# Box stage of a gated cross-attention kernel: order of the turned rows, queue of the small loads, place of the first normalization

### Which function is being tuned?

```python
def box_relational_embedding(boxes, dim_g=16):
    ...
    delta_x = jnp.log(jnp.clip(jnp.abs((cx - jnp.swapaxes(cx, 1, 2)) / w), 0.001, None))
    delta_y = jnp.log(jnp.clip(jnp.abs((cy - jnp.swapaxes(cy, 1, 2)) / h), 0.001, None))
    delta_w = jnp.log(w / jnp.swapaxes(w, 1, 2))
    delta_h = jnp.log(h / jnp.swapaxes(h, 1, 2))
    ...
    return jnp.concatenate([jnp.sin(mul), jnp.cos(mul)], axis=-1)
...
emb = box_relational_embedding(boxes)
g = jax.nn.relu(jnp.einsum('bnmd,hd->bhnm', emb, Wg) + bg[None, :, None, None])
q = (queries @ Wq.T + bq).reshape(b, nq, H, D_K).transpose(0, 2, 1, 3)
k = (keys @ Wk.T + bk).reshape(b, nk, H, D_K).transpose(0, 2, 1, 3)
v = (values @ Wv.T + bv).reshape(b, nk, H, D_V).transpose(0, 2, 1, 3)
a = jnp.einsum('bhqd,bhkd->bhqk', q, k) / jnp.sqrt(jnp.float32(D_K))
mn = jax.nn.softmax(jnp.log(jnp.clip(g, 1e-06, None)) + a, axis=-1)
out = jnp.einsum('bhqk,bhkd->bqhd', mn, v).reshape(b, nq, H * D_V)
...
x = x + jnp.tanh(g_xattn[0]) * xattn(_layernorm(x, axis=-1), ctx, ctx, boxes, ...)
x = x + jnp.tanh(g_ffn[0]) * ffn(_layernorm(x, axis=-1), ...)     # 8 experts, top 2
```

### What was edited?

The keys' terms z and the centres are turned, copied out and stored first, and the 16 bank loads of y come after them. The 16 small loads of `bx_att` are issued by GpSimd instead of ScalarE, the sizes wait for the boxes alone and no longer for the rows of weights and bias, and the arithmetic on `bx_att` goes to the end of VectorE's part. ScalarE makes the high parts of the three weights after z and the centres. The layer norm of the first sequence (statistics, square root, scaling) moves from the start of `project` into VectorE's and ScalarE's loops over y.

```diff
--- before.py
+++ after.py
@@ -86,8 +86,11 @@
         self.bq, self.bk = m.sb("bq", [P, PAIRS]), m.sb("bk", [P, PAIRS])
         self.xt, self.ct = m.sb("xt", [P, NB, D]), m.sb("ct", [P, KD, S])
         self.w_in = [m.sem(f"w{n}_in") for n in "qkv"]
+        self.stats, self.mv = m.sb("stats", [P, NB, 6]), m.sb("mv", [P, NB, 2])
+        self.sd, self.rstd, self.eps = m.sb("sd", [P, NB]), m.sb("rstd", [P, NB]), m.sb("eps", [P, 1])
         self.w_high, self.w_ready, self.b_in, self.x_in, self.c_in = (
             m.sem(n) for n in ("w_high", "w_ready", "b_in", "x_in", "c_in"))
+        self.stat, self.scaled, self.normed = (m.sem(n) for n in ("stat", "scaled", "normed"))
 
 
 def box_terms(nc, boxes, wg_rows, bg_row, y_dram, z_dram, c_dram, centre, inv_size, ahead, x, ctx_t, wq, wk, wv, bq, bk):
@@ -123,22 +126,28 @@
         crow = zc[C_AT:C_AT + 2, :]
         psy = [m.ps(f"psy{i}", [P, 512]) for i in range(BANKS)]
 
-        loaded, loaded_att, ident_done = m.sem("loaded"), m.sem("loaded_att"), m.sem("ident_done")
+        loaded, rows_in, loaded_att, ident_done = m.sem("loaded"), m.sem("rows_in"), m.sem("loaded_att"), m.sem("ident_done")
         step, logs, sines = m.sem("step"), m.sem("logs"), m.sem("sines")
         turned, moved, row_moved = m.sem("turned"), m.sem("moved"), m.sem("row_moved")
         row_stored = [[m.sem(f"row{part}_stored{i}") for i in range(2)] for part in ("hi", "lo")]
         row_low, z_stored, zlow_stored = m.sem("row_low"), m.sem("z_stored"), m.sem("zlow_stored")
         NY, NZ = NT // 2, NT * P // 512
 
+        Y0 = 2 * NZ
+
         def place(part, i):
 
-            if i < NY:
-                g, t = divmod(2 * i, GT)
+            if i >= Y0:
+                g, t = divmod(2 * (i - Y0), GT)
                 return row[part][g % 2][:, t:t + 2].rearrange("p t e n -> p (t e n)")
-            return zrow[part][:, (i - NY) * 512:(i - NY + 1) * 512]
+            return zrow[part][:, i * 512:(i + 1) * 512]
 
         def bank(i):
-            return psy[i % BANKS][0:HALF if i < NY else SEP, :]
+            return psy[i % BANKS][0:HALF if i >= Y0 else SEP, :]
+
+        def lows(i):
+
+            return i + 1 if i < NZ else NZ + max(i - Y0 + 1, 0)
 
         block = ctx.enter_context(nc.Block())
 
@@ -151,23 +160,23 @@
         @block.sync
         def _(sp):
             sp.dma_start(bx[:], boxes.rearrange("(t p) c -> p t c", p=P)).then_inc(loaded, 16)
-            sp.dma_start(wgb[:], wg_rows.partition_broadcast(P)).then_inc(loaded, 16)
-            sp.dma_start(y[:, 0, SEP - 1, :], bg_row.partition_broadcast(P)).then_inc(loaded, 16)
+            sp.dma_start(wgb[:], wg_rows.partition_broadcast(P)).then_inc(rows_in, 16)
+            sp.dma_start(y[:, 0, SEP - 1, :], bg_row.partition_broadcast(P)).then_inc(rows_in, 16)
             for stage, w, arrived in zip(ahead.stages, (wq, wk, wv), ahead.w_in):
                 sp.dma_start(stage[:], w.rearrange("(k p) n -> p k n", p=P)).then_inc(arrived, 16)
+            sp.dma_start(ahead.xt[:], x[0:S, :].rearrange("(t p) d -> p t d", p=P)).then_inc(ahead.x_in, 16)
             sp.dma_start(ahead.bq[:], bq).then_inc(ahead.b_in, 16)
             sp.dma_start(ahead.bk[:], bk).then_inc(ahead.b_in, 16)
-            sp.dma_start(ahead.xt[:], x[0:S, :].rearrange("(t p) d -> p t d", p=P)).then_inc(ahead.x_in, 16)
             sp.dma_start(ahead.ct[:], ctx_t[:, 0:S].rearrange("(k p) s -> p k s", p=P)).then_inc(ahead.c_in, 16)
 
-            for g in range(NT // GT):
-                sp.wait_ge(row_moved, GT // 2 * (g + 1))
-                for stack in (0, 1):
-                    store_rows(sp, g, 0, stack)
-            sp.wait_ge(row_moved, NY + 2 * NZ)
+            sp.wait_ge(row_moved, Y0)
             sp.dma_start(c_dram.rearrange("c b m -> c (b m)"), crow).then_inc(z_stored, 16)
             for stack in (0, 2):
                 sp.dma_start(z_dram[stack].rearrange("k b m -> k (b m)"), zrow[0].bitcast(F32)).then_inc(z_stored, 16)
+            for g in range(NT // GT):
+                sp.wait_ge(row_moved, Y0 + GT // 2 * (g + 1))
+                for stack in (0, 1):
+                    store_rows(sp, g, 0, stack)
             for i in range(2):
                 sp.wait_ge(row_stored[0][i], 64 * (NT // GT // 2))
             sp.wait_ge(z_stored, 48)
@@ -175,6 +184,13 @@
         @block.gpsimd
         def _(pool):
             make_identity(nc, pool, ident, ident_done)
+            order = boxes.rearrange("(t e g q) c -> g e q t c", e=2, g=8, q=8)
+            for g in range(8):
+                for e in range(2):
+                    at = 16 * g + 8 * e
+                    pool.dma_start(bx_att[at:at + 8], order[g, e]).then_inc(loaded_att, 16)
+            pool.wait_ge(row_low, NZ)
+            pool.dma_start(z_dram[1].rearrange("k b m -> k (b m)"), zrow[1].bitcast(F32)).then_inc(zlow_stored, 16)
 
             pool.wait_ge(moved, 2)
             for g in range(NT // GT):
@@ -182,10 +198,8 @@
                     pool.wait_ge(ahead.w_high, g + 2)
                     nc.gpsimd.tensor_tensor(ahead.w[g + 1][1][:], ahead.stages[g + 1][:], ahead.w[g + 1][0][:].bitcast(F32), ALU.subtract
                                             ).then_inc(ahead.w_ready, 1)
-                pool.wait_ge(row_low, GT // 2 * (g + 1))
+                pool.wait_ge(row_low, NZ + GT // 2 * (g + 1))
                 store_rows(pool, g, 1, 2)
-            pool.wait_ge(row_low, NY + NZ)
-            pool.dma_start(z_dram[1].rearrange("k b m -> k (b m)"), zrow[1].bitcast(F32)).then_inc(zlow_stored, 16)
             for i in range(2):
                 pool.wait_ge(row_stored[1][i], 32 * (NT // GT // 2))
             pool.wait_ge(zlow_stored, 16)
@@ -200,15 +214,18 @@
                 ins.then_inc(step, 1)
                 dve.wait_ge(step, count[0])
 
+            def low(i):
+                dve.wait_ge(row_moved, i + 1)
+                nc.vector.tensor_tensor(place(1, i), bank(i), place(0, i).bitcast(F32), ALU.subtract).then_inc(row_low, 1)
+
             nc.vector.memset(halfpi[:], HALF_PI)
+            nc.vector.memset(ahead.eps[:], EPS)
             nc.vector.memset(z[:, :, SEP - 1:SEP], 1.0)
-            dve.wait_ge(loaded, 48)
+            dve.wait_ge(loaded, 16)
             link(nc.vector.tensor_tensor(size[:], bx[:, :, 2:4], bx[:, :, 0:2], ALU.subtract))
             link(nc.vector.tensor_scalar(size[:], size[:], 1.0, None, ALU.add))
             link(nc.vector.tensor_tensor(mid[:], bx[:, :, 0:2], bx[:, :, 2:4], ALU.add))
             link(nc.vector.tensor_scalar(mid[:], mid[:], 0.5, None, ALU.mult))
-            nc.vector.tensor_copy(y[:, 1:NT, SEP - 1, :],
-                                  y[:, 0, SEP - 1, :].unsqueeze(1).to_broadcast([P, NT - 1, H]))
             dve.wait_ge(logs, 1)
             for f in range(2):
                 link(nc.vector.tensor_scalar(turn[:, :, f:4:2], lg[:], 100.0 * FREQ[f] / TWO_PI, None, ALU.mult))
@@ -217,7 +234,10 @@
             link(nc.vector.tensor_tensor(frac[:], turn[:], whole[:], ALU.subtract))
             link(nc.vector.tensor_single_scalar(mag[:].bitcast(I32), frac[:].bitcast(I32), 0x7FFFFFFF, op=ALU.bitwise_and))
             dve.wait_ge(sines, 2)
-            nc.vector.tensor_copy(z[:, :, 0:8], sc[:].rearrange("p t s k -> p t (s k)"))
+            link(nc.vector.tensor_copy(z[:, :, 0:8], sc[:].rearrange("p t s k -> p t (s k)")))
+            dve.wait_ge(rows_in, 32)
+            nc.vector.tensor_copy(y[:, 1:NT, SEP - 1, :],
+                                  y[:, 0, SEP - 1, :].unsqueeze(1).to_broadcast([P, NT - 1, H]))
 
             def times(out, part, s, w):
 
@@ -233,15 +253,24 @@
                 times(tmp[:], part, 0, 4)
                 link(nc.vector.tensor_tensor(y[:, part, 4:8, :], y[:, part, 4:8, :], tmp[:], ALU.subtract))
                 dve.sem_inc(moved, 1)
-            dve.wait_ge(loaded_att, 256)
-            link(nc.vector.tensor_tensor(size_att[:], bx_att[:, :, 2:4], bx_att[:, :, 0:2], ALU.subtract))
-            link(nc.vector.tensor_scalar(size_att[:], size_att[:], 1.0, None, ALU.add))
-            nc.vector.reciprocal(inv_size[:], size_att[:])
-            link(nc.vector.tensor_tensor(centre[:], bx_att[:, :, 0:2], bx_att[:, :, 2:4], ALU.add))
-            nc.vector.tensor_scalar(centre[:], centre[:], 0.5, None, ALU.mult)
-
-            for i in range(NY + NZ):
-                if i == NY // 2:
+                if part.start == 0:
+                    for i in range(NZ):
+                        low(i)
+            dve.wait_ge(ahead.x_in, 16)
+            for t in range(NB):
+                nc.vector.bn_stats(ahead.stats[:, t, :], ahead.xt[:, t, :]).then_inc(ahead.stat, 1)
+            dve.wait_ge(ahead.stat, NB)
+            for t in range(NB):
+                nc.vector.bn_aggr(ahead.mv[:, t, :], ahead.stats[:, t, :]).then_inc(ahead.stat, 1)
+            for i in range(Y0, Y0 + NY):
+                if i == Y0 + NY // 4:
+                    dve.wait_ge(ahead.scaled, 1)
```

(89 more changed lines are left out.)

### What does the profiler show before the change?

The page is one execution under the profiler, slowest core; times in us unless marked ns, Lnnn a source line. Parts: engine busy times, 40 slices in busy tenths (PEclk is TensorE's granted clock), DMA queues, the critical chain, the costliest instruction groups (busy, mean ns, idle before and its releaser), DMA issues. The chain is left out here.

```text
span 2335.2 us, 44298 instructions
## 1 busy us (share of the span) xinstructions
PE 2105.3 (90%) x16782; PEld 1618.2 (69%) x16782; DVE 1819.3 (78%) x2682; ACT 1309.8 (56%) x1582; POOL 779.1 (33%) x907
## 2 busy tenths in 40 slices
PE   1599999967999999999999999999599399999998
PEld 1366666646666766776766766766377299999998
DVE  5488888866989988888998879898465378888876
ACT  3233333337766767666666656664155266666664
POOL 2222222222333334333343323341136424443344
PEclk9799999988999999999999999999699699999999
DMA  5434434337666666656666656664211568888884
GB/s 141 111 128 153 153 127 171 137 121 192 168 156 169 153 170 162 161 150 169 154 172 168 159 137 170 154 172 102 91 52 64 174 206 233 237 237 237 227 236 122
DMA packets 372315, 373.46 MB, mean 160 GB/s; under 512 B 75963, under 2 KB 335803, under 8 KB 372091
## 3 DMA queue, kind: packets, MB, share of 16 engines
q1 hardware_dynamic: 344568, 349.48, 53.4%
q0 software_dynamic: 22240, 20.21, 4.2%
q10 hardware_dynamic: 5312, 1.12, 0.3%
HBM read 221.23 MB, written 83.40 MB: 130 GB/s over the span
## 5 line engine op out<-in xcount | busy, mean ns | idle before, releaser
L934 ACT ACTIVATE att_prob<-att_ps_s 128x1024 f32<-128x1024 f32 x256 | 255.5, 1023 | 345.3 <-PE att_ps_s L1155 184.3
L1029 DVE SCALAR_TENSOR_TENSOR att_prob<-att_ps_g,att_prob 128x512 f32<-128x512 f32 x512 | 328.5, 682 | 135.5 <-PE att_ps_g L1175 133.0
L470 DVE TENSOR_REDUCE prj_top<-prj_ps_s 128x2 f32<-128x1024 f32 x256 | 300.6, 1217 | 74.1 <-PE prj_ps_s L582 74.0
L1189 PE MATMUL att_ps_v<-att_prob,att_v 128*64 128x256 f32 x2048 | 281.6, 396 | 3.7 <-DVE att_acc L1038 3.7
L865 POOL TENSOR_TENSOR att_dist<-att_cm,centre 128x256 f32<-128x256 f32 x128 | 88.8, 712 | 583.6 <-DVE att_turn L1016 334.1
L1175 PEld LDWEIGHTS att_ps_g<-att_wide,att_raw 64*128 64x128 f32 x4096 | 271.5, 189 | 17.1
L1175 PE MATMUL att_ps_g<-att_wide,att_raw 64*128 64x128 f32 x4096 | 272.1, 273 | 0.0
L1155 PE MATMUL att_ps_s<-att_q,att_k 64*128 64x256 f32 x2048 | 266.2, 379 | 0.0
L1050 DVE TENSOR_TENSOR att_prob<-att_prob 128x1024 f32<-128x1024 f32 x192 | 244.2, 1272 | 0.0
L1155 PEld LDWEIGHTS att_ps_s<-att_q,att_k 64*128 64x128 f32 x2048 | 196.5, 188 | 24.7
L1189 PEld LDWEIGHTS att_ps_v<-att_prob,att_v 128*64 128x64 f32 x2048 | 125.6, 137 | 75.5 <-DVE att_acc L1038 4.9
(11 more groups left out here) (301 smaller groups left out, 5507.9 us busy)
## 6 DMA issues: line engine op xcount, KB each, us to landing
att_raw<-att_feat SPq DMA_DIRECT2D x512, 128.0 KB, 3.3
first_w<-in_w SPq DMA_DIRECT2D x40, 1024.0 KB, 5.9
ex_w<-in_w SPq DMA_DIRECT2D x38, 1024.0 KB, 5.9
att_k<-k_rows SPq DMA_DIRECT2D x64, 512.0 KB, 6.2
att_v<-v_rows SPq DMA_DIRECT2D x64, 512.0 KB, 5.7
q_rows<-prj_q_full SPq DMA_DIRECT2D x32, 512.0 KB, 2.7
k_rows<-prj_k_full SPq DMA_DIRECT2D x32, 512.0 KB, 3.5
v_rows<-prj_v_full SPq DMA_DIRECT2D x32, 512.0 KB, 4.4
```

Of the source, the lines that this page charges most:

```text
L470: nc.vector.tensor_reduce(top[s.i][:, t, 2 * s.j:2 * s.j + 2], ps_s[t % 2][:], op=ALU.max, axis=AX).then_inc(max_done, 1)
L934: nc.scalar.activation(out, ps_s[q % 2][:].rearrange("p e (a s) -> p e a s", a=2), ACT.Exp).then_inc(exp_done, 1)
L1029: nc.vector.scalar_tensor_tensor(out=p, in0=ps_g[:, e, :].rearrange("p (h n) -> p h n", h=H), scalar=GEO_MIN, in1=p, op0=ALU.max, op1=ALU. ...
L1189: last = nc.tensor.matmul(ps_v[64 * e:64 * e + 64, a, :], v_sb[u.i][:, DK * h:DK * h + DK], prob[u.p][:, h, :], start=True, stop=True)
```

### How long did it take before?

| | us |
|---|---|
| time, median of 3 runs (lowest, highest) | 2338.86 (2327.72, 2341.66) |
| profiled execution, its own time | 2336.93 |
| span of the profile | 2335.2 |
| PE busy over the span | 2105.3 (90%) |
| DVE busy | 1819.3 (78%) |
| ACT busy | 1309.8 (56%) |
| POOL busy | 779.1 (33%) |
| first instruction of `project` on VectorE (L443) | 86.75 |
| first matmul of the first projection (L573) | 98.51 |

### Faster or slower?

Change in run time: -1.1%.

| | before | after |
|---|---|---|
| kernel, median of 4 runs each (lowest, highest), us | 2337.86 (2327.72, 2341.66) | 2311.70 (2304.68, 2312.14) |
| profiled execution, its own time | 2336.93 | 2304.68 |
| span of the profile | 2335.2 | 2303.1 |
| first high store of y issued | 38.05 | 34.48 |
| next block begins (first instruction on GpSimd) | 86.68 | 74.00 |

The ratio is 0.9889, 95% interval 0.9867 to 0.9912: 1.1% faster, 26 us by the medians. The prediction was 2319 us within 2309 to 2330.

What follows compares the result with a forecast made beforehand. The sines' wait for ScalarE's small loads, then the y store stream, were taken to bind the first 98 us. Savings of 13 us (box stage) and 6.8 us (layer norm) gave 2338.9 - 20 = 2319 us, range 2309 to 2330.

Steps and rivals of the forecast that it cites:

- the two terms: Box stage ending at 73.5 instead of 86.7 us, 13 us saved; layer norm out of the projection's start, 6.8 us saved.
- The front: Start of the box stage: sines wait for ScalarE issuing small loads until 22.0 us; moving these brings them about 13 us forward.
- The start of the y stores and their length: Box stage: first high store of y at 36.5 us, last landing at 73, with 7.1 MB taking 36 us.
- The assumed rate: Stream of y rows in the box stage: 7.1 MB of stores at 195 GB/s, 36 us.
- the sum: Box stage: first high store at 36.5 us, 36 us of y stores, last landing at 73, end at 73.5.
- The tail: End of the box stage: z and centre stores, issued at 77.3 us, delayed the next block to 86.7; now under other work.
- The layer norm: Start of the projection: first transposes came after 7.5 us behind the norm, now 0.7 us behind the identity; 6.8 us saved.
- The rival: Box stage: GpSimd's subtractions hold VectorE's statistics and scaling, y stream starts behind 50 us; 2343 us, no separate chance given.
- The later stages: Everything after the first 98 us: work unchanged, so an earlier saving passes to the end one for one.

Runs made afterwards that it cites:

- second pair: Kernels before and after, both unchanged, run and profiled again: 2333.5 us before, 2313.8 us after, ratio 0.9924.

### Why was the prediction right, and where its terms were off?

The main cause of the gain is the shorter way to the first matmul of the projection, 98.51 to 79.15 us, 19.4 us in the two profiles and 20.0 in a second pair. The prediction had put 20 us there: 13 from an earlier end of the box stage and 6.8 from the layer norm. Measured were 12.7 and 6.7. Of the 12.7 us, 10.1 come from taking the 16 small loads off ScalarE's sequencer. The total of the two terms held, the split inside the box stage did not.

**The front.** The prediction held that ScalarE's sequencer, busy with 16 small loads, kept the sines waiting, and that moving the loads brings them 13 us forward. They came 16.2 us earlier (25.17 to 8.99), because the sizes also no longer wait for the rows of weights and bias and begin 4.35 us earlier (10.52 to 6.17). This front was the largest cause within the stage: with only the loads moved and the sizes waiting for the boxes alone, the kernel before ended the stage at 76.6 instead of 86.7 us and took 0.9948 of its time (0.9930 to 0.9966); with the loads put back on ScalarE the changed kernel ended the stage at 89.9 instead of 74.0 us and took 2327.0 us. In the former the first y store was set by the landing of the weights and no longer by the sines: ScalarE waited 5.98, 4.30 and 1.38 us for the three weights that it copies ahead of y.

**The start of the y stores and their length.** Predicted were a first store at 36.5 us, a last landing at 73 and the stage's end at 73.5. The first store came at 34.48, the last landing at about 73.6 and the stage's end at 74.0. So from first store to end it took 39.5 us, not 37: the start was put 2 us too late and the length 2.5 us too short, and the two errors nearly cancelled, which is luck. The assumed rate was not the error. From 35.75 to 71.5 us the transfers moved 192 GB/s in the mean, against 195 assumed, and ScalarE's waits of 9.0 and 9.4 us for stored buffers show that they set the pace. What the sum hardly counted are the ends of the stream. Read in slices of 2.75 us, they are 1.3 us from the first issue to the full rate, and 2.5 us from 71.5 us to the stage's end, where the slice has 58 GB/s; the sum had 0.5 us for both. In four profiles of kernels that store z and the centres first, the stretch from first store to end took 38.8 to 41.4 us.

**The tail.** Before, the stores of z and the centres came behind the y stream. The prediction let their new place carry almost all of the stage's gain, since it saw the first y store come only 1.5 us earlier. The runs split the 12.7 us otherwise. The loads' move, with the sizes' shorter wait, brings the first y store from 38.05 to 28.93 us (9.1 us) and trims the way behind it by 1.0; the new order puts the first y store back to 34.48 (5.6 us lost) and removes the tail (8.1 us; with only these stores put last again the changed kernel ended the stage at 82.12 instead of 74.00 us): 9.1 + 1.0 - 5.6 + 8.1 = 12.6. So the new order is worth 2.6 us net, and only once the front is early. With the loads on ScalarE, the new order ended the stage 3.2 us later than the old one.

**The layer norm.** Predicted 6.8 us, measured 6.7 us in the profiles and 7.0 with the norm put back alone. The rival, that GpSimd's subtractions would hold VectorE's scaling and so the stage, was right in the hold and wrong in the price: the four scalings took 6.60 us beside GpSimd's subtraction and 3.40 us in the projection, but with the norm back in the projection the stage still ended at 74.3 us. The wait for the square root held the first y store for 1.5 us, and that did not reach the end either. The rival's 2343 us did not follow from its own condition: with a y stream from 50 us and the prediction's other terms the stage ends at about 87 us and the 6.8 us are still saved, which is 2332 us. With the loads back on ScalarE the first y store did come at 50.34 us, and the kernel took 2327.0 us. The page "SBUF — State Buffer" of the Trainium skill, section "Who interferes with whom", says that VectorE's tensor_scalar and GpSimd can exclude each other for a whole instruction. The trace agrees: the scaling of 8 bias columns took 4.47 us beside GpSimd's subtraction before and 0.16 us after, where GpSimd was free:

```profile
51.80 6.65 POOL L183 TENSOR_TENSOR prj_wv_lo<-prj_stage_v,prj_wv_hi 128x2048 fp32r<-128x2048 f32 x1
...
54.01 4.47 DVE L251 TENSOR_SCALAR prj_bq<-prj_bq 128x8 f32<-128x8 f32 x1
```

```profile
37.54 4.50 POOL L199 TENSOR_TENSOR prj_wv_lo<-prj_stage_v,prj_wv_hi 128x2048 fp32r<-128x2048 f32 x1
...
46.72 0.16 DVE L280 TENSOR_SCALAR prj_bq<-prj_bq 128x8 f32<-128x8 f32 x1
```

**The later stages.** They were predicted to keep their time. The medians first differed by 26 us, 7 more than the first matmul showed. In the repeat, the kernel after took 2313.8 us against 2333.5 of the kernel before, 19.7 us less (ratio 0.9924, 0.9907 to 0.9940), close to what the first matmul shows. Both profiles of the kernel after came from the fastest of four executions; the other six took 2311.4 to 2314.4 us. The scatter-adds of the expert stage ran over 432.1 us in these two profiles, against 437.7 before; but the changed kernel with only the norm moved back or only the z stores last, with the same later code, had 437.3 and 437.4. The rest of the difference, about 7 us in the first pair, lies between the first matmul and the scatter-adds, a stretch that took 1784 to 1795 us over eight profiles of all variants. So the change is not shown to speed the later stages up; why executions differ there stays open.

### What carries over to other kernels?

Count what a sequencer issues ahead of its first arithmetic: 16 loads of 4 KB held ScalarE for 21 us, 11 of them with its input ready, and moving them to GpSimd, which had nothing else to do then, was worth 10.1 us of the stage, with the sizes waiting for the boxes alone; the new order of the rows was worth another 2.6. Where a stage ends with a wait for stores, put small ones of few rows in front of the long stream, but price what they push back at the stream's start. When two terms of a sum rest on the same stream, test each alone: here a right total hid two errors of 2 and 2.5 us. And give a stream its ends: a size divided by a rate left out about 3 us of start and drain here.

### What did the runs show of the hardware?

Moving the 16 small loads to GpSimd slowed the large loads beside them. Issue to landing of the three weights, with the loads on GpSimd (kernel after), then on ScalarE (its variant):

```profile
prj_stage_q<-in_wq SPq DMA_DIRECT2D x1, 1024.0 KB, 10.5
prj_stage_k<-in_wk SPq DMA_DIRECT2D x1, 1024.0 KB, 15.7
prj_stage_v<-in_wv SPq DMA_DIRECT2D x1, 1024.0 KB, 18.4
```

```profile
prj_stage_q<-in_wq SPq DMA_DIRECT2D x1, 1024.0 KB, 7.5
prj_stage_k<-in_wk SPq DMA_DIRECT2D x1, 1024.0 KB, 9.6
prj_stage_v<-in_wv SPq DMA_DIRECT2D x1, 1024.0 KB, 11.9
```

The third weight took 6.5 us longer from issue to landing. In the kernel before with only the loads moved and the sizes' wait shortened it was 19.2 us against 12.0 before, and there ScalarE had to wait for them; in the new order the casts come at 25.4 us and do not.

The stores from few partitions ran at a low rate. The transfers of z (9 partitions) and the centres (2), with nothing beside them, moved at 72 GB/s in the kernel after (27.5 to 30.25 us) and at 63 in the kernel before (79.75 to 82.5 us), where the 72-partition rows of y move at 169 to 232. The z and centre stores are also few and small (464 KB in all), and no run separates that from the number of partitions. The page "DMA: Bandwidth & Descriptors" of the Trainium skill, section "Why a DMA increments its semaphore by 16 and not by 1", says that the number of engines a transfer uses is the largest, up to 16, that divides its slowest dimension, so 9 and 2 here. No view read here shows the engines one by one; the low rates are in line with it.
